# GCN layers: own row added by TensorE's accumulated identity products, row order made by ScalarE

### Which function is being tuned?

```
x = layernorm(x + gat(x, edge_attr, src, dst, ...))        # 100000 nodes, 50000 edges, 64 features
h = x
for W, b in (W0, b0), (W1, b1), (W2, b2):                  # relu(h) ahead of the second and third
    xw  = h @ W
    deg = segment_sum(ew, col);  dis = rsqrt(deg)          # ew has 1.0 for each node's own loop
    out = segment_sum(xw[row] * (dis[row] * ew * dis[col]), col) + b
    h = out
x = layernorm(x + relu(h))
```

### What was edited?

VectorE's add of the own row is gone. ScalarE copies the sums from feature-major `SS` into row-major `PR`, in the slot of the chunk itself, ahead of the flags of the next chunk. TensorE replaces each transpose by two accumulated products with the identity, the first of `PR`, the second of `XD`. The stored sums (`pre_dram`) no longer hold the own row, so the seam adds it separately. The waits follow: the loads of `XD` wait for the transposes in all layers, TensorE waits for the load, and the scan waits until the `PR` copy two chunks back has read its buffer.

```diff
--- before.py
+++ after.py
@@ -462,9 +462,7 @@
 
                 def load(k, b, free=None):
                     if free is not None:
-                        need(S["l_pre"], CH * l + free)
-                        if l < 2:
-                            need(S["l_tr"], (k + (CH * l - 1)) * 2)
+                        need(S["l_tr"], (k + (CH * l - 1)) * 2)
                     sp.dma_start(XD[:, b], tab_slots(l, k)).then_inc(l_in[b], 16)
                     if l < 2:
                         sp.dma_start(sdT[:, b, :], sdT_dram[bass.ds(k * C, C), :]).then_inc(l_in[b], 16)
@@ -888,8 +886,9 @@
 
                 def sums_T(b, q0, q1):
                     for q in range(q0, q1):
-                        last = tr(TR1[:, (q - q0) * P:(q - q0 + 1) * P], PR[:, b, 2 * q:2 * q + 2, :].rearrange("p t f -> p (t f)"),
-                                  ident[:, :])
+                        part, pair = TR1[:, (q - q0) * P:(q - q0 + 1) * P], slice(2 * q, 2 * q + 2)
+                        mm(part, lhsT=PR[:, b, pair, :].rearrange("p t f -> p (t f)"), rhs=ident[:, :], start=True, stop=False)
+                        last = mm(part, lhsT=XD[:, b, pair, :].rearrange("p t f -> p (t f)"), rhs=ident[:, :], start=False, stop=True)
                     last.then_inc(S["l_tr"], 1)
 
                 def bias_rows(b, c0, c1):
@@ -905,11 +904,11 @@
                 def gcn(k, b, half):
                     at = CH * l + k
                     pe.wait_ge(S["l_pre"], at + 1)
+                    pe.wait_ge(l_in[b], l * 2 * HALF + (half + 1) * (32 if l < 2 else 16))
                     since(S["l_ev"], at * 2)
                     sums_T(b, 0, 4)
                     since(S["l_y"], at)
                     if l < 2:
-                        pe.wait_ge(l_in[b], l * 2 * HALF + (half + 1) * 32)
                         bias_rows(b, 0, 512)
                         bias_rows(b, 512, W)
                     pe.wait_ge(S["l_ev"], at * 2 + 1)
@@ -1169,8 +1168,12 @@
                     fn(AS[:, :, 1:C1], same[:, bass.ds(k * C, C)].unsqueeze(1).to_broadcast([P, D, C]), ACT.Copy)
                     fn(ew_p, ew[:, bass.ds(k * C, C)], ACT.Copy).then_inc(S["flags_in"], 1)
 
-                def gcn(k, b):
+                def gcn(k, b, half):
                     at = CH * l + k
+                    act.wait_ge(S["l_scan"], at + 1)
+                    since(S["l_tr"], (at - 1) * 2)
+                    act.wait_ge(l_out[0][b], l * HALF + half * 16)
+                    fn(PR[:, b].rearrange("p t f -> p f t"), SS[:, b, 0:D, 1:C1], ACT.Copy).then_inc(S["l_pre"], 1)
                     if not isinstance(k, int) or k + 1 < CH:
                         flags(k + 1)
                     since(S["l_z"], at - 1)
@@ -1187,7 +1190,7 @@
                             for s in BEFORE[b]:
                                 dense(l, j + 1, s)
                         k = j * R4 + b
-                        gcn(k, b % 2)
+                        gcn(k, b % 2, j * 2 + b // 2)
                         if l == 2 and isinstance(k, int) and k in EARLY:
                             finish(EARLY.index(k), EARLY.index(k))
 
@@ -1608,15 +1611,12 @@
                     dve.wait_ge(S["flags_in"], at + 2)
                     tt(B[:, 0:D, 1:C1].rearrange("p f t -> p t f"), GX[:, b], repeat(ew_p, D), ALU.mult).then_inc(S["l_gfree"], 1)
                     dve.wait_ge(S["l_gfree"], at + 1)
+                    since(S["l_pre"], at - 1)
                     v.tensor_tensor_scan(SS[:, b2, 0:D].rearrange("p f t -> p (f t)"), AS.rearrange("p f t -> p (f t)"),
                                          B[:, 0:D].rearrange("p f t -> p (f t)"), 0.0, ALU.mult, ALU.add).then_inc(S["l_scan"], 1)
                     dve.wait_ge(S["l_scan"], at + 1)
                     if isinstance(k, int) and k == CH - 1:
                         v.tensor_copy(LS[:, 0:D], SS[:, 1, 0:D, C]).then_inc(S["chain_in"], 1)
-                    dve.wait_ge(l_in[b2], (l * 2 * HALF) + (half + 1) * (32 if l < 2 else 16))
-                    dve.wait_ge(l_out[0][b2], l * HALF + half * 16)
-                    since(S["l_tr"], (at - 1) * 2)
-                    tt(PR[:, b2], SS[:, b2, 0:D, 1:C1].rearrange("p f t -> p t f"), XD[:, b2], ALU.add).then_inc(S["l_pre"], 1)
 
                 def rows_of(k, b, j):
                     b2, half, cs, at = b % 2, j * 2 + b // 2, bass.ds(k * C, C), CH * l + k
@@ -1658,8 +1658,9 @@
 
                 def seam():
                     carried(2 + l)
+                    do(tt(su[:, :], yrow[:, :], SL[:, 2 * P:2 * P + D], ALU.add))
                     dve.wait_ge(S["s_row"], 48 + 16 * l)
-                    tt(su[:, :], prow[:, :], SL[:, 2 * P:2 * P + D], ALU.add).then_inc(S["s_mid"], 1)
+                    tt(su[:, :], prow[:, :], su[:, :], ALU.add).then_inc(S["s_mid"], 1)
                     dve.wait_ge(S["s_midT"], l + 1)
                     v.tensor_copy(prT[:, :], SL[0:D, 0:P]).then_inc(S["s_prT"], 1)
                     dve.wait_ge(S["s_mm"], l + 1)
```

### What did one profiled run look like?

One profiled execution on the slowest core, in us unless ns is written; L12 is line 12 of the kernel. 1 busy time (PEld: TensorE's weight loads), 2 busy tenths in 40 slices (PEclk: granted clock), 3 DMA queues, 4 the chain that ended last, 5 costly groups with the idle time before them and its releaser, 6 DMA issues.

```text
span 3191.8 us, 42482 instructions
## 1 busy us (share of the span) xinstructions
PE 1689.9 (53%) x10241; PEld 1442.9 (45%) x10241; DVE 1948.2 (61%) x3695; ACT 1180.3 (37%) x2741; POOL 2379.9 (75%) x2458
## 2 busy tenths in 40 slices
PE   3666665766666466666566566657676662000000
PEld 2555564656656455555355555535555542000000
DVE  6877785888888654545345444436887776633430
ACT  2666665455445433333232333315555441100000
POOL 6777777777777377777757777757777777777777
PEclk9999997555555677777677777758988885555555
DMA  4777674444444466566465565538787764221210
GB/s 140 227 219 215 206 227 130 148 153 143 157 153 133 172 210 200 192 207 201 141 215 194 196 214 194 190 110 274 261 268 257 251 206 159 93 74 66 78 55 19
DMA packets 291965, 554.23 MB, mean 174 GB/s; under 512 B 65759, under 2 KB 74205, under 8 KB 291838
## 3 DMA queue, kind: packets, MB, share of 16 engines
q1 hardware_dynamic: 216254, 478.05, 43.0%
q0 software_dynamic: 75584, 74.78, 10.8%
HBM read 309.38 MB, written 245.87 MB: 174 GB/s over the span
## 4 chain that ended last, share of the span: by engine, by line
POOL 43%; issue 15%; DMA 6%; DVE 2%; PE 1%; POOLq 1%; ACT 0%; SPq 0%; DVEq 0%; ACTq 0%
POOL GX L633 32%; POOL out_rows L677 10%; DMA GX<-tab_dram,ix 6%; POOL ix L595 0%; POOL G L633 0%; POOLq L677 0%; PE ps L901 0%; DVE B L1609 0%; PE ps L896 0%; DVE SS L1611 0%; DMA tab_dram<-yrow,seam_i 0%; PE ps L891 0%; DVE PR L1619 0%; DMA G<-in_x,ix 0%; DVE SS L1481 0%
## 5 line engine op out<-in xcount | busy, mean ns | idle before, releaser
L633 POOL DMA_INDIRECT GX<-tab_dram,ix x1176 | 1183.6, 1006 | 354.1 <-issue 340.0
L633 POOL DMA_INDIRECT G<-in_x,ix x392 | 396.6, 1012 | 117.9 <-issue 116.8
L677 POOL DMA_INDIRECT out_rows<-G,ix x392 | 385.8, 984 | 118.5 <-issue 117.9
L633 POOL DMA_INDIRECT GX<-in_x,ix x392 | 380.3, 970 | 118.1 <-issue 115.7
L755 PE MATMUL ps<-ident,G 128*128 128x128 f32 x1564 | 266.0, 298 | 49.1 <-DMA G<-tab_dram 30.6
L1607 DVE COPY B<-SS 128x64 f32<-128x64 f32 x84 | 19.9, 237 | 414.2 <-DMA GX<-tab_dram,ix 414.1
L1133 ACT ACTIVATE rows_sb<-DH 128x512 f32<-128x512 f32 x196 | 122.1, 623 | 343.9 <-DVE DH L1565 343.9
L755 PEld LDWEIGHTS ps<-ident,G 128*128 128x128 f32 x1564 | 200.6, 154 | 57.0 <-issue 51.9
L1565 DVE TENSOR_TENSOR DH<-ps,b_bc 128x512 f32<-128x512 f32 x196 | 130.3, 686 | 150.8 <-PE ps L934 150.8
L1029 ACT ACTIVATE junk_a<-ps,slotf 128x196 bf16<-128x196 f32 x392 | 161.1, 423 | 138.0 <-DVE isend L1405 138.0
L934 PE MATMUL ps<-W1b,TS 128*128 128x128 f32 (+1 forms) x782 | 132.1, 324 | 151.0 <-DVE DH L1565 151.0
(11 more groups left out here) (291 smaller groups left out, 4759.4 us busy)
## 6 DMA issues: line engine op xcount, KB each, us to landing
tab_dram<-rows_sb SPq DMA_DIRECT2D x291, 256.0 KB, 4.2
G<-tab_dram SPq DMA_DIRECT2D x291, 256.0 KB
tab_dram<-Y SPq DMA_DIRECT2D x84, 448.0 KB, 2.6
IN<-tab_dram SPq DMA_DIRECT2D x84, 448.0 KB
pre_dram<-PR SPq DMA_DIRECT2D x84, 448.0 KB, 5.7
IN<-srcT_dram SPq DMA_DIRECT2D x98, 256.0 KB
G<-in_x SPq DMA_DIRECT2D x97, 256.0 KB
rows_sb<-tab_dram SPq DMA_DIRECT2D x97, 256.0 KB
```

The source lines that it names most:

```text
L633: nc.gpsimd.indirect_dma_start(out=buf[:, b, t, :], out_offset=None, in_=table, in_offset=bass.IndirectOffsetOnAxis(ap=ix[:, b, t:t + 1], ...
L677: nc.gpsimd.indirect_dma_start(out=out, out_offset=bass.IndirectOffsetOnAxis(ap=ix2[:, b, t:t + 1], axis=0), in_=OB[:, b, t, :], in_offset ...
```

### How fast was the old version?

| what | value |
|---|---|
| time, median of 3 runs (lowest to highest) | 3197.39 us (3195.07 to 3203.76) |
| the profiled execution: its time, its span | 3193.54 us, 3191.8 us |
| busy share of the span: GpSimd, VectorE, TensorE matmul, ScalarE | 75%, 61%, 53%, 37% |
| chain that ended last: GpSimd in all, its gathers at line 633, DMA `GX` | 43%, 32%, 6% |
| gathers at line 633 from `tab_dram`, 1176 in three layers | 1183.6 us, mean 1006 ns |
| `PR` add, line 1619 | 84 times, median 1676 ns |
| transposes of `PR`, line 891 | 588, mean 345 ns |
| ScalarE copy of 128x896 (line 1169) | about 0.91 us |

### Did it help?

Change in run time: -0.22%.

The changed kernel took 3192.49 us (median of 12 runs, 3185.79 to 3195.97) against 3197.21 us (12 runs, 3195.07 to 3206.12): ratio 0.9978, 95% interval 0.9968 to 0.9988. The ratio compares the means and gives 0.22%; the medians lie 4.7 us apart, 0.15%. That is faster, clear of the noise, and a twelfth (by the medians) to an eighth (by the means) of the 57 us that were forecast.

The account below looks back on a forecast made before the run. GpSimd's back-to-back gathers were taken to set the pace in the GCN layers; -66 us from shorter gathers, +5 us third layer and +4 us layer ends gave -57 us: 3140 us, 8 times in 10 between 3120 and 3172 us.

Parts of the forecast that it names:

- the 57 us that were forecast: Whole kernel: -66 us from shorter gathers, +5 us in the third layer, +4 us at the layers' ends.
- about 22 us a layer would come back: GCN layers: 366 gathers at mean 1001 ns against an undisturbed 0.94 us; three layers give about 66 us.
- slack for the added work: Second layer: 7 us a chunk (192/27), first taken as alike, against a loop grown by 2 to 3 us a chunk.
- the four gather buffers: Third layer, slack 0.9 us a chunk: loop falls behind, catches up in the last four chunks without dense blocks; 5 us off.
- The copy was put at 0.9 us: ScalarE's added copy in each chunk's loop, about 0.9 us a chunk.
- The added products: TensorE's loop: seven more products a chunk, 0.15 to 0.35 us each; with the copy, 2 to 3 us a chunk.
- the strongest way to the other side: Third layer's loop becomes the limit, the copy holding back the multiply's flags: some 60 us lost, kernel about 3210 us.
- within 0.3%: Kernel time within 0.3% of before: chance 0.06, against 0.90 for faster and 0.04 for slower by more.
- At the layers' ends 4 us were set down: Path at each layer's end: copy replaces the 1.68 us add (minus 0.7 us), seven products add 2 us; 4 us in all.

### Why was the prediction wrong?

The main cause of the outcome: the change freed GpSimd's gathers, which gave 19.6 and 19.3 us in the first two GCN layers, but in the third it put ScalarE's copy of the sums directly ahead of TensorE's accumulated products, in series with them. That loop, at 19.6 us a chunk (17.8 us before), became slower than the gathers, fourteen of which need 17.4 us, and the layer went from 540.2 to 582.3 us. With the copy moved one slot forward and nothing else changed, the third layer took 525.4 us and the kernel 3138.28 us instead of 3192.49 us. Part of that loop's length is TensorE's clock, which stood at its lower level in some of these waits.

Point by point:

- The forecast said that VectorE's add, with two operands in SBUF, stalls the gather beside it, and that about 22 us a layer would come back. This held. The first two layers gave 19.6 and 19.3 us. With the add left in place and only its second operand moved to PSUM, every layer fell to between 513.7 and 520.3 us and the kernel took 3130.76 us.
- It said that the first two layers have slack for the added work, 7 us a chunk. This held: after the change VectorE still waited 213.7 us in the second layer for gathered rows.
- It said that in the third layer, with 0.9 us of slack a chunk, the four gather buffers would let the loop fall behind and catch up in the last chunks, and took off 5 us. This is the step that failed. The gathers did run ahead: the last of them started 65.8 us before the layer's last store, where it had been 15.3 us, and they lost only 9.2 us to full buffers. But a layer ends with its loop, not with its gathers, and the last four chunks did not make up the delay. With the add kept and only its second operand moved to PSUM the third layer took 520.3 us; the changed one took 62 us more, where 5 us were set down.
- Two sizes beneath that step were too small. The copy was put at 0.9 us, from a ScalarE instruction of the same 128x896 elements; it takes 1.71 us. The added products were put at seven of 0.15 to 0.35 us, about 2 us a chunk; in fact a transpose was one instruction of TensorE and an identity product of the same tile is two, so 7 instructions a chunk became 28, and TensorE's busy time for them in the third layer went from 36.1 to 206.3 us (107.4 + 98.9), 6.1 us more a chunk.
- The sizes alone would not have done it. With the copy and the old transposes the third layer took 524.1 us; with all 28 instructions and no copy, and undisturbed gathers, 520.8 us; with both, 582.3 us. What was missed is the order. The flags that the copy holds back were not the cost: with the old transposes VectorE waited 53.7 us for them, and 58.1 us in the changed kernel. Before, `PR` was ready a slot early, and TensorE transposed under ScalarE's dense work and flags. After, ScalarE makes `PR` in the chunk's own slot, so that the copy, the first products, the eviction, the other products and the scaling stand in one row of waits, 7.9 to 11.9 us long and 9.7 us in the mean.
- The forecast had no term for TensorE's clock, and the loop holds one. The row of waits took 8.0 us where the granted clock was 1.00 and 11.9 us where it was 0.57, with the same instructions; had all 28 chunks taken 8 us, the layer would be up to some 48 us shorter (an estimate). Over the third layer the granted clock was 0.87, and 0.91 once the copy was moved forward. A lower clock by itself is not the cause: with the copy and the old transposes it was 0.82 and the layer took 524.1 us. How much of the loss is the waiting and how much the clock that came with it stays open.
- The loss was named as the strongest way to the other side, with 60 us in the third layer and a time of 3210 us. The loss was of that size; the time was not, because the two sides of that sentence were added wrongly: 66 us gained and 60 us lost leave about 3191 us, which is what came out. The outcome that came, within 0.3%, had been given a chance of 0.06.
- At the layers' ends 4 us were set down. The second layer gained 19.3 us, and 20.4 us (534.4 to 514.0 us) in the kernel that keeps the add with its second operand in PSUM. That leaves about 1 us, less than the 5 us by which layers with the same work differ between kernels.

### What carries over to other kernels?

When an operation moves to another engine, ask in which slot of that engine's program it now stands and who waits for it there, before asking how long it takes: here the same copy, one slot earlier, was worth 54 us. Slack is to be read for each stage, and the buffers ahead of the consumer did not add to it here. When a row of waits is timed from one slot, read the granted clock beside it and time its neighbours too. A VectorE operation beside a GpSimd queue of indirect DMAs should have at most one operand in SBUF if it can: here 84 adds of 1.7 us cost some 66 us of a launch, though VectorE itself had time to spare.

### What did the hardware show unexpectedly?

- A gather that starts during the add doesn't slow in proportion, it waits: starts 0.32 and 0.16 us into adds of 1.67 and 1.70 us ended 0.77 us after the adds' ends, for 2.12 and 2.31 us instead of 0.94 us.
- In float32 the identity product costs two TensorE instructions where the transpose costs one: 588 instructions became 2352 for twice the tiles. The two together took 0.22 us in the chain where the granted clock was 1.00, and 0.43 us at the lower level.
- The same number of elements, 128x896 in float32, took ScalarE 1.71 us from feature-major to row-major rows and 0.95 us straight (the square of the final rows). VectorE shows the same: 1.68 us for the reordering add, 1.09 us for the scaling of `Y`. That the access order is the cause was not tried by itself.
